# Transposes of wide row blocks split in two, casting loads issued at other steps, and more staging buffers in a fused transformer layer

### What does this kernel compute?

```python
q, k, v = x @ w_q.T, x @ w_k.T, x @ w_v.T
sigma = elu(q) + 1
mem_out = sum_m softmax_m(mean_s(raw_m)) * (sigma @ memories[m]) / clip(raw_m)   # raw_m = sigma @ memory_norms[m]
local_out = softmax(mask(qh @ kh.T * hd**-0.5)) @ vh                             # per head, hd = 128
x = layernorm(x + (g * mem_out + (1 - g) * local_out) @ w_o.T)                   # g = sigmoid(gate)
h = square(relu(bitlinear(x, w_up)))
x = layernorm(x + bitlinear(h, w_down))
# bitlinear(x, w): round(x * 127 / max|x|) by rows, times round(w / mean|w|) clipped to -1..1, both rescaled
```

### Which lines change?

- A row block with more than 8 key blocks is transposed by two DMAs: 8 key blocks, and the rest.
- The load of `kw` waits in addition for the scores of step 3 of the pair before, that of `vw` for those of step 11. Before, they went out at the end of step 15 and of step 7.
- The loads of sigma go from GpSimd's queue to SyncE's, between given steps; the first memory block is loaded in quarters beside the last weights.
- The staging of weight pieces has three source buffers (two before), sigma's has six (three before). 40 pieces are made ternary during attention (48 before); the retrieval makes 24 (16 before).
- The cells of the last three stages rotate over 7 PSUM banks (6 before).
- ScalarE adds and subtracts the rounding constant in the up projection, where VectorE did both in one instruction.
- The down weights of column blocks 1 and 2 change their places: block 1 is now loaded whole once all pieces are made, block 2 in two halves, the second once the first down cells may start.

```diff
-NA, NM, NP = 48, 64, 128
+NA, NM, NP = 40, 64, 128
 def pieces_a(step):
-    return max(0, min(NA, (step - PIECE_STEP + 1) * NA // 98))
+    return max(0, min(NA, (step - PIECE_STEP + 1) * NA // 82))
...
-        wdn = [tile("wdn%d" % u, 128, NCI * CH, F8, at) for u, at in enumerate((65536, 81920, 114688, 98304))]
+        wdn = [tile("wdn%d" % u, 128, NCI * CH, F8, at) for u, at in enumerate((65536, 114688, 81920, 98304))]
...
         def bank_of(c):
-            return 2 + c % 6
+            return 1 + c % 7
...
+        def halves(step):
+            blocks = 2 * (step % 8 + 1)
+            return [(0, blocks)] if blocks <= 8 else [(0, 8), (8, blocks)]
+        def pt_full(step):
+            return 16 * sum(len(halves(i)) for i in range(step % 4, step + 1, 4))
...
                 if p:
                     g.wait_ge(ac_mm, CELL["k", p - 1, 7] + 1)
+                    g.wait_ge(s_mm, 16 * p - 12)
                 else:
                     g.wait_ge(q_mm, 32 + 4)
                 g.dma_start(kw[:], wkB.ap()[p * 128:(p + 1) * 128, :]).then_inc(k_in, 16)
+                if p == NPAIR - 1:
+                    first_memory(0)
                 if p:
                     g.wait_ge(ac_mm, CELL["v", p - 1, 15] + 1)
+                    g.wait_ge(s_mm, 16 * p - 4)
...
             g.wait_ge(cell_mm, UP + 48)
-            made(NM + 24)
-            g.dma_start(wdn[1][:, 0:8192], wdn8.ap()[128:256, 0:8192]).then_inc(wd_in[1], 16)
+            made(NM + 40)
+            g.dma_start(wdn[2][:, 0:8192], wdn8.ap()[256:384, 0:8192]).then_inc(wd_in[2], 16)
             made(NP)
-            g.dma_start(wdn[2][:], wdn8.ap()[256:384, :]).then_inc(wd_in[2], 16)
+            g.dma_start(wdn[1][:], wdn8.ap()[128:256, :]).then_inc(wd_in[1], 16)
...
             g.wait_ge(cell_mm, DN)
-            g.dma_start(wdn[1][:, 8192:16384], wdn8.ap()[128:256, 8192:16384]).then_inc(wd_in[1], 16)
+            g.dma_start(wdn[2][:, 8192:16384], wdn8.ap()[256:384, 8192:16384]).then_inc(wd_in[2], 16)
...
             def turn(step):
                 i, half = divmod(step, 2)
-                blocks = 2 * (step % 8 + 1)
                 sy.wait_ge(n_v, step + 1)
                 if i >= 3:
                     sy.wait_ge(ac_mm, CELL["o", i - 3, 0] + 1)
-                dst = pt[i % 3][:, 0:blocks * 256].rearrange("p (c w) -> p c w", w=256)
-                sy.dma_start(dst[:, :, half * 128:(half + 1) * 128], pp[step % 4][:, 0:blocks * 128], transpose=True
-                             ).then_inc(pt_in[step % 4], 16)
+                for s0, s1 in halves(step):
+                    dst = pt[i % 3][:, s0 * 256:s1 * 256].rearrange("p (c w) -> p c w", w=256)
+                    sy.dma_start(dst[:, :, half * 128:(half + 1) * 128], pp[step % 4][:, s0 * 128:s1 * 128],
+                                 transpose=True).then_inc(pt_in[step % 4], 16)
+            def sigma(dcs):
+                for dc in dcs:
+                    sy.dma_start(sigT[:, dc * OWN:(dc + 1) * OWN], sigd.ap()[dc * 128:(dc + 1) * 128, :]
+                                 ).then_inc(sig_in, 16)
...
+                if step == LAST_PAIR + 1:
+                    for i in range(6):
+                        sy.wait_ge(sig_st[i], 16 * len(range(i, NQ, 6)))
+                    sy.wait_ge(ac_mm, CELL["k", 7, 7] + 1)
+                    sigma(range(0, 4))
+                if step == LAST_PAIR + 3:
+                    sigma(range(8, 12))
...
                 if step == THR_STEP:
                     sy.wait_ge(sw_red, 64)
-                    fetch(0)
-                    fetch(1)
+                    for i in range(3):
+                        fetch(i)
                 while stored < pieces_a(step):
                     store(stored)
-                    if stored + 2 < NA:
-                        fetch(stored + 2)
+                    if stored + 3 < NA:
+                        fetch(stored + 3)
                     stored += 1
...
-            if c >= 6:
-                t.wait_ge(cell_ev, c - 5)
+            if c >= 7:
+                t.wait_ge(cell_ev, c - 6)
...
                     s.activation(sq[half][:], rbuf[ss][:, k * 1024:(k + 1) * 1024], AF.Square,
                                  scale=s2c[:, ss:ss + 1]).then_inc(sq_s, 1)
+                    s.wait_ge(sq_s, n + 1)
+                    sset(s.activation(sq[half][:], sq[half][:], AF.Identity, bias=magc[:, 0:1]))
+                    if n >= 2:
+                        s.wait_ge(rt_in[half], 16 * (n // 2))
+                    else:
+                        s.wait_ge(xt_in, 128)
+                    s.activation(rq[half][:], sq[half][:], AF.Identity, bias=magn[:, 0:1]).then_inc(rq_v, 1)
...
-                if n >= 3:
-                    v.wait_ge(q_ev, n - 2)
-                    v.wait_ge(raw_mm, n - 2)
-                    v.wait_ge(sig_st[n % 3], 16 * (n // 3))
+                if n >= 6:
+                    v.wait_ge(raw_mm, n - 5)
+                    v.wait_ge(sig_st[n % 6], 16 * (n // 6))
...
-                v.tensor_scalar(rq[n % 2][:], sq[n % 2][:], MAGIC, MAGIC, ALU.add, ALU.subtract).then_inc(rq_v, 1)
```

More of the change, by code:

```diff
@@ L158, in build_program @@
         qexp = [tile("qexp0", 128, CH, F32, 180224), tile("qexp1", 128, CH, F32, 182272)]
-        sig = [tile("sig%d" % i, 128, CH, BF16, 184320 + 1024 * i) for i in range(3)]
+        sig = [tile("sig%d" % i, 128, CH, BF16, 163840 + 1024 * i) for i in range(6)]
         maskb = tile("maskb", 128, 256, BF16, 187392)
@@ L183, in build_program @@
         staging = []
[L184 to L189, removed]
+        for name, sources, late in (("a", (188416, 192512, 196608), 200704), ("m", (163840, 167936, 204800), 172032),
+                                    ("u", (114688, 118784, 122880), 126976)):
+            staging.append(([tile("wst%s%d" % (name, i), 128, 1024, F32, at) for i, at in enumerate(sources)],
+                            tile("tnb" + name, 128, 1024, BF16, late),
+                            [tile("tout%s%d" % (name, i), 128, 1024, F8, late + 2048 + 1024 * i) for i in range(2)]))
         swdn = [tile("swdn%d" % i, 128, 1024, F32, at) for i, at in enumerate((73728, 77824, 176128, 180224))]
@@ L209, in build_program @@
         magc = tile("magc", 128, 1, F32, 208896)
+        magn = tile("magn", 128, 1, F32, 208960)
         sw4 = tile("sw4", 128, 4, F32, 208928)
@@ L250, in build_program @@
             sem(n) for n in ("q_mm", "q_cp", "q_ev", "q_relu", "q_exp", "raw_mm", "raw_v"))
-        sig_st = [sem("sig_st%d" % i) for i in range(3)]
+        sig_st = [sem("sig_st%d" % i) for i in range(6)]
         s_mm, mx_v, p_s, n_v = (sem(n) for n in ("s_mm", "mx_v", "p_s", "n_v"))
@@ L264, in build_program @@
         t_mm, t_ev = sem("t_mm"), sem("t_ev")
-        wt_in, wt_st = [sem("wt_in0"), sem("wt_in1")], [sem("wt_st0"), sem("wt_st1")]
+        wt_in, wt_st = [sem("wt_in%d" % i) for i in range(3)], [sem("wt_st0"), sem("wt_st1")]
         th_v = sem("th_v")
@@ L335, in chunk, with first_memory, memory @@
                                 ).then_inc(x_in[lc] if lc else x0_in[dq], 16)
+            def first_memory(dq):
+                g.wait_ge(wt_st[0], 16 * (NA // 2))
+                g.wait_ge(wt_st[1], 16 * (NA // 2))
+                g.dma_start(memt[mem_slot(0)][:, dq * 2048:(dq + 1) * 2048],
+                            memB.ap()[0:128, dq * 2048:(dq + 1) * 2048]).then_inc(mem_in[mem_slot(0)], 16)
+            def memory(k):
+                for dq in range(4):
+                    g.dma_start(memt[mem_slot(k)][:, dq * 2048:(dq + 1) * 2048],
+                                memB.ap()[k * 128:(k + 1) * 128, dq * 2048:(dq + 1) * 2048]
+                                ).then_inc(mem_in[mem_slot(k)], 16)
             def query_weights(oc):
@@ L361, in pool_program @@
                 g.dma_start(vw[:], wvB.ap()[p * 128:(p + 1) * 128, :]).then_inc(v_in, 16)
[L364 to L385, removed]
-            g.wait_ge(ac_mm, CELL["v", 7, 15] + 1)
[L387 to L391, removed]
+            first_memory(1)
+            g.wait_ge(s_mm, LAST_PAIR + 4)
+            first_memory(2)
+            first_memory(3)
+            g.wait_ge(ac_mm, CELL["v", 7, 15] + 1)
+            g.wait_ge(s_mm, LAST_PAIR + 12)
+            memory(1)
+            g.wait_ge(ac_mm, CELL["o", 63, 0] + 1)
+            for k in range(2, 16):
+                if k >= 5:
                     g.wait_ge(m_mm, 8 * (k - 4))
@@ L476, in sync_program @@
                 sy.wait_ge(q_ev, n + 1)
-                sy.dma_start(sigd.ap()[oc * 128:(oc + 1) * 128, lc * 256:(lc + 1) * 256], own_half(sig[n % 3][:])
-                             ).then_inc(sig_st[n % 3], 16)
+                sy.dma_start(sigd.ap()[oc * 128:(oc + 1) * 128, lc * 256:(lc + 1) * 256], own_half(sig[n % 6][:])
+                             ).then_inc(sig_st[n % 6], 16)
                 if n >= 20:
@@ L489, in fetch @@
                 kept, given, row, col = piece(i)
```

(76 more changed lines are left out.)

### What did one profiled run look like?

How to read it: one execution, slowest core, us unless ns; L and a number is a source line. 1 busy time by engine, 2 the same in 40 slices (tenths; PEclk the granted TensorE clock), 3 DMA queues, 4 the chain that set the end, 5 groups by cost and what they waited for, 6 DMA issues and landing times.

```text
span 2082.4 us, 28496 instructions; the slowest of 8 cores (2023.7 to 2082.4 us)
## 1 busy us (share of the span) xinstructions
PE 1874.5 (90%) x10044; PEld 966.7 (46%) x10044; DVE 1038.2 (50%) x1574; ACT 443.1 (21%) x727; POOL 97.4 (5%) x186
## 2 busy tenths in 40 slices
PE   5899999999559999993899999999999988859998
PEld 1334347667245765761444444444444333324443
DVE  1136764566326666541246654443666767742222
ACT  1233223344214444441200000000222111110000
POOL 3000000000000000011000000001000000000000
PEclk9999999999779999997999999999999999979999
DMA  9938764878997877879499977667658888783211
GB/s 158 168 80 226 234 200 86 163 154 145 90 91 149 165 159 151 168 165 129 82 218 254 238 192 181 156 159 148 236 152 228 202 223 217 197 261 98 81 41 41
DMA packets 301750, 337.58 MB, mean 162 GB/s; under 512 B 229163, under 2 KB 245676, under 8 KB 293804
## 3 DMA queue, kind: packets, MB, share of 16 engines
q1 hardware_dynamic: 276428, 214.09, 44.8%
q0 software_dynamic: 25184, 121.66, 28.3%
HBM read 323.13 MB, written 37.75 MB: 173 GB/s over the span
## 4 chain that ended last, share of the span: by engine, by line
PE 64%; DMA 19%; DVE 7%; issue 4%; ACT 3%; SPq 2%; DVEq 0%; POOL 0%; ACTq 0%; POOLq 0%
PE ps_all L654 21%; PE ps_all L808 10%; PE ps_all L623 9%; PE ps_all L613 8%; PE ps_all L594 8%; DMA wst<-wdnB 7%; DMA pt<-pp 5%; PE ps_all L690 3%; PE ps_all L672 3%; DMA sigd<-sig 2%; DVE tout L990 2%; DMA xTb<-xB 2%; DMA yb<-x_own 2%; DVE tnb L987 1%; ACT pp L870 1%
## 5 line engine op out<-in xcount | busy, mean ns | idle before, releaser
L654 PE MATMUL ps_all<-mem,sigT 128*128 128x512 bf16 x2048 | 447.4, 380 | 8.7 <-DMA sigT<-sigd 6.9
L654 PEld LDWEIGHTS ps_all<-mem,sigT 128*128 128x128 bf16 x2048 | 199.8, 98 | 248.6 <-issue 12.4
L997 DVE TENSOR_REDUCE nmax<-ps_all 128x1 f32<-128x256 f32 (+7 forms) x128 | 173.7, 1357 | 269.4 <-PE ps_all L675 245.9
L594 PE MATMUL ps_all<-xTb,wq 128*128 128x512 bf16 x1024 | 245.8, 395 | 23.8 <-DMA xTb<-xB 22.6
L794 PE MATMUL ps_all<-wup,xqT 128*128 128x512 fp8e4 x1024 | 232.7, 388 | 31.6 <-DVE r L1123 31.6
L623 PE MATMUL ps_all<-vw,xTb 128*128 128x256 bf16 x2048 | 235.8, 274 | 23.4 <-ACT vv L846 23.4
L808 PE MATMUL ps_all<-wdn,rqT 128*128 128x512 fp8e4 x1024 | 222.6, 381 | 23.3 <-DMA wdn<-wdn 23.3
L613 PE MATMUL ps_all<-xTb,kw 128*128 128x512 bf16 x1024 | 231.1, 380 | 3.4 <-ACT vv L846 3.4
L623 PEld LDWEIGHTS ps_all<-vw,xTb 128*128 128x128 bf16 x2048 | 199.9, 98 | 52.3 <-issue 24.4
L870 ACT ACTIVATE pp<-ps_all,nmax 128x256 bf16<-128x256 f32 (+7 forms) x128 | 155.9, 1218 | 196.6 <-DVE nmax L997 99.3
L794 PEld LDWEIGHTS ps_all<-wup,xqT 128*128 128x128 bf16 x1024 | 100.1, 99 | 164.1 <-issue 53.7
(11 more groups left out here) (124 smaller groups left out, 1173.1 us busy)
## 6 DMA issues: line engine op xcount, KB each, us to landing
swst<-wupB SPq DMA_DIRECT2D x64, 512.0 KB, 4.7
wst<-wupB SPq DMA_DIRECT2D x64, 512.0 KB, 4.8
mem<-memB POOLq DMA_DIRECT2D x64, 512.0 KB, 15.3
swdn<-wdnB SPq DMA_DIRECT2D x64, 512.0 KB, 10.4
wst<-wdnB SPq DMA_DIRECT2D x64, 512.0 KB, 4.7
wq<-wqB POOLq DMA_DIRECT2D x16, 512.0 KB, 48.3
xTb<-xB POOLq DMA_DIRECT2D x16, 512.0 KB, 54.8
kw<-wkB POOLq DMA_DIRECT2D x8, 1024.0 KB, 10.9
```

The lines of the kernel that those rows point to most:

```text
L594: mm = t.matmul(ps[n % 4][:, 0:CH], wq[oc][:, dc * 128:(dc + 1) * 128], xTb[:, lc * 8192 + dc * CH: lc * 8192 + (dc + 1) * CH], start=(dc ...
L654: mm = t.matmul(dst[:, 0:CH], sigT[:, dc * OWN + ss * 128: dc * OWN + (ss + 1) * 128], memt[mem_slot(k)][:, dc * CH:(dc + 1) * CH], start= ...
L997: v.tensor_reduce(nmax[:, c:c + 1], scores(step), AX.X, ALU.max, negate=True).then_inc(mx_v, 1)
```

### How long did it take before?

| | before |
|---|---|
| time, median of 3 runs (lowest to highest) | 2086.06 us (2066.03 to 2095.47) |
| profiled execution: time, span of its slowest core (core 0) | 2084.03 us, 2082.4 us |
| spans of the eight cores, shortest (core 2) to longest (core 0) | 2023.7 to 2082.4 us |
| busy on core 0: TensorE, VectorE, ScalarE | 1874.5, 1038.2, 443.1 us |
| VectorE busy between 1560 and 1800 us (240 us, up projection) | 176.61 us |
| landing of a `kw` load, median: whole execution; 480 to 700 us | 10.9 us; 23.4 us |
| TensorE waiting for a transpose (`pt<-pp`): core 0, core 2 | 54.7 us, 20.2 us |

### Did it help?

Run time went down by 4.2%.

| | before | after |
|---|---|---|
| ratio after / before, 95% interval | | 0.9576 (0.9477 to 0.9676) |
| runs of the changed kernel | | 1985.76, 1991.81, 1999.66 and 2000.07 us |
| span of the slowest core in the profiled execution | 2082.4 us (core 0) | 1984.1 us (core 3) |
| shortest span of a core | 2023.7 us | 1973.2 us |
| TensorE busy, mean granted clock (slowest core) | 1874.5 us, 0.964 | 1859.5 us, 0.980 |

Two of the six runs of the changed kernel (2183 and 2212 us) ran with one die at a granted clock of 0.85 to 0.87; such runs are left out of every ratio and median here.

A forecast was written before the change was run, and what follows sets the result against it. TensorE, busy 1874.5 of 2082.4 us, was taken as the bound. Core 0: 2082 - 86 - 47 = 1949 us; core 2: 2024 - 20 - 47 = 1957; plus 8 us for remaining stalls: 1965 us, between 1925 and 2030.

The forecast's parts named there:

- The collision: In attention, wide transposes and casting loads going out beside them stall TensorE; moving loads and smaller transposes win up to 86 us.
- three long standstills: Attention windows on core 0 with TensorE busy only 36.3 of 60, 16.6 of 40 and 8.2 of 47 us.
- the forecast's quiet core: Core 2, which waited only 20.2 us for transposes and still took 2023.7 us.
- The sum for attention, 86 us: Core 0's idle time in three attention windows, taken as won: 23.7 + 23.4 + 38.8 us.
- the third standstill: Last of three attention windows on core 0: TensorE busy 8.2 of 47 us, with 38.8 us expected back.
- The forecast's floor: Core 2, with little stall to lose, comes to 2024 - 20 - 47 = 1957 us.
- forecast at 22 us: Up projection: of 31.6 us waiting for evictions, fewer VectorE roundings, a third buffer and a seventh bank win 22 us.
- The 17 us for the down weights: Of 23.3 us waiting for down weights, 17 go as column block 1 no longer waits for the up projection's end.
- The 8 us for sigma: Of TensorE's 14.9 us of waiting put down to sigma, 8 us were expected to go.
- The way to slower: 14 attention loads still take 23.4 us, costing 4.5 each, 63 in all; about 2105 us, slower by over 2% 0.04.

### Why was the prediction right, and where its sum was not?

The kernel became faster because loads from GpSimd's queue no longer go out just behind a wide transpose (with the old moments of the loads put back alone, it took 32 us more), and because VectorE no longer holds the up projection back (35.0 us less on the slowest cores). Forecast were 1965 us (1925 to 2030), which is 0.942 of the 2086.06 us before; measured is a ratio of 0.9576 (0.9477 to 0.9676), or 1998 us of these. The four terms of the forecast's sum were 86, 22, 17 and 8 us; on the slowest cores they came to 55, 35, 3 and 6. That the total lies within the range is owed in part to the up projection, which gave 13 us more than it was credited with.

**The collision was read rightly.** The forecast took the three long standstills of the slowest core for a collision of transposes with loads, since two of them began as such a load went out. Added alone to the kernel before, the two waits that delay the loads of `kw` and `vw` brought TensorE on one core from 462.11 to 505.13 us of work in 520 us of attention; the time of the whole kernel then fell to 0.9894 (0.9777 to 1.0012), which is not clear of no change, since the stalls at the end of attention stayed (18.8 to 35.5 us of waiting for transposes on every core). Taken alone out of the changed kernel, their loss cost 32 us (ratio 0.9731, 0.9685 to 0.9777, against 0.9576, 0.9477 to 0.9676). In a stall a packet of SyncE's queue took 229 ns of an engine, else 36 ns. Two things the forecast did not see: the load goes out behind the transpose of 14 key blocks and not behind the widest, of 16, and a collision is not the rule. Of 104 loads that went out so on the eight cores before, 13 took over 20 us to land. That the traced slowest core had two of them, and the forecast's quiet core none, is chance as far as the record shows. The Trainium skill, page "DMA: Bandwidth & Descriptors", section "Rules for kernel authors", says where DMA transposes must be put one behind another so that data stay right, and that a transpose next to ordinary DMAs needs nothing. It does not speak of time. In this case's trace a transpose of 14 key blocks beside a load from GpSimd's queue landed after 38.7 us in one stall of core 0, where 8.0 to 12.6 us was usual beside such a load on that core.

**The split was credited too much.** The forecast said that the change moves the loads away and makes the transposes smaller, without telling which counts. With one transpose per row block the changed kernel took no longer (0.9554, 0.9522 to 0.9586); the split alone gave 1.0048 (0.9990 to 1.0105). The split does not carry the gain.

**The sum for attention, 86 us, came to 55.** The forecast gave back all of the idle time of the three windows. Attention and retrieval on the slowest cores went from 1123.3 to 1068.7 us. The prices left out were new waits behind the stalls: sigma arrives later, since its last loads now stand in SyncE's queue behind transposes and then land after about 15 us (20.7 us of waiting, 6.9 before), and at the end of the retrieval TensorE waits 8.9 + 4.0 us for VectorE. Together, less the 6.9 us from before, they make 26.7 of the 31 us that are missing. Both lie where the third standstill was, which began with loads of sigma and of the memories and which the forecast counted as gone whole. The forecast's floor shows the same: it gave core 2, the quiet one, another 20 us here and 1957 us in all, but attention and retrieval of core 2 became 7 us longer (1061.5 to 1068.4 us), and it took 1979.2 us. With the last quarter of sigma back on GpSimd's queue the wait for it fell to 7.4 us, but transposes stalled for 19.2 us and the kernel was no faster (0.9646, 0.9531 to 0.9761). The wait for VectorE was read from the trace, not tested.

**The up projection was forecast at 22 us and gave 35** (264.2 to 229.2 us). The reason, less work for VectorE, was right; the size was not. With only the rounding back on VectorE the up projection took 247 to 256 us on the eight cores (226.6 to 232.5 us changed), and the kernel 0.9667 (0.9612 to 0.9722) of the time before, 0.9 points more than changed. By the medians of the eight cores (229.8 changed, 253.0 with the rounding back, 267.7 before) some 23 us belong to the rounding and some 15 to the other parts that act there, such as the third source buffer and the seventh bank, which were not told apart.

**The 17 us for the down weights were wrong.** The step that failed: that column block 1 waited for the end of the up projection. It waits, before and after, until the last ternary pieces are stored. On core 0 before, TensorE ended the up projection at 1827.1 us, and the second half of block 1 left at 1844.16 us, right behind block 2, which waited for the last pieces; on core 3 of the changed kernel TensorE ended it at 1731.6 us and VectorE its last ternary piece at 1744.6 us, and block 1 left at 1746.95 us. Before (block 2, then block 1), and after (block 1):

```profile
1843.56 0.53 POOL L443 DMA_DIRECT2D wdn<-wdn  x1 [83.20 <-DMA wdn<-tout]
1844.16 0.53 POOL L447 DMA_DIRECT2D wdn<-wdn  x1
```

```profile
1746.95 0.53 POOL L449 DMA_DIRECT2D wdn<-wdn  x1 [70.10 <-DMA wdn<-toutu]
```

The wait fell by 3 us only, from 23.3 to 20.1 on the slowest cores: with TensorE up to seven cells ahead, VectorE's remaining work comes out at the seam between the two projections. This is read from the trace; no run moved the pieces.

**The 8 us for sigma in the projection of the queries came to 6.** TensorE's wait for VectorE there fell from 14.9 to 9.8 us, and the stage from 326.6 to 320.6 us. Which part of the change did it was not tested.

**The way to slower did not come.** It held that the loads, issued about 19 us before they are needed, still take 23 us. On core 3 they landed after 10.4 us (`kw`) and 10.2 us (`vw`) in the median, in about half of the time they have, and TensorE waited for none: the 23 us had been measured in a stretch with stalls. Its sum was also off: 2082 + 63 - 47 is 2098 us, not 2105.

### What carries over to other kernels?

When DMA engines count as busy and little moves, compare packets and engine time per queue inside and outside the stretch; here a packet that cost six times as much went with a collision, and the moment of the issue was what had to change. Two waits on a semaphore, which hold a load back by some 19 us, took the stalls out of the pairs of heads, which smaller transposes did not. After a stall is taken away, look at what comes next at the same place: here a third of the expected gain became other waits.

### What did the runs show of the hardware?

- In a stall that began with one 1 MB load from GpSimd's queue 0.5 us behind a transpose of 14 key blocks, a packet of the other queue took 229 ns of an engine, where 36 ns was measured outside, and the load landed after 38.2 us, where 10.7 was measured outside. Not every such load did this: 13 of 104 on the eight cores landed after 21.3 to 38.3 us, the others after at most 14.9 us. Held back by four steps in the changed kernel, none of 112 loads took more than 11.9 us. What decides between them is open, and so is what the engines do meanwhile.
- Transposes of at most 8 key blocks in place of up to 16 did not take the stalls away: the longest landings by core went from 32.7 to 46.3 us to 26.8 to 41.1 us, and the time did not fall (ratio 1.0048, 0.9990 to 1.0105).
- A stall also costs clock: the granted clock was 0.65 to 0.80 in the three windows in which TensorE stood still for long (1.2 GHz for a part of them) and 1.00 (2.4 GHz) in attention without a stall. For the same 3962 matmuls of attention TensorE was busy 558.4 us on core 0 before, at a clock of 0.96, and 553.4 us on core 3 after, at 0.99. That is 5 of the 15 us by which its busy time fell in all (1874.5 to 1859.5); 9 came from the up projection (232.6 to 223.6 us).
